# A two-layer vision tower on one core: first-layer queries and keys split and copied apart, gray image moved, spare products removed

### What does this kernel compute?

```
gray  = 0.2989 r + 0.587 g + 0.114 b
edge  = (|conv(gray, scharr_x)| + |conv(gray, scharr_y)|) / 2
h = edge                                    # (8, 256, 256)
h = h + attention0(layernorm(h))            # 16 heads of 16, softmax(q k^T / 4) v
h = h + layernorm(h) @ ternary(W).T
h = h + attention1(layernorm(h))            # 64 random features a head, linear attention
h = h + gated_ffn(layernorm(h))             # 704 hidden, 8-bit fake quantisation, scales over all images
```

### Which lines change?

The first layer's queries (first half of `qkf[0]`, `parts[0]`) and keys (second half) get their own rounding, splitting and copying; the queries' three VectorE instructions run before the second layer's `split_max`, the keys' after `normalise`. SyncE copies all parts of the queries and then all of the keys. `gray` runs before the last normalisation of an earlier image on VectorE, and `gray_red` after two exponentials and not six on ScalarE. At the first image the column reads come after the stack copies and the edge products of the second image after the row scores. The spare products before row scores become 30 at the first image (8 before), 16 at the last (as before), and none at the others (8 before); 20 before the second image's edge products go.

```diff
+PIECES = (2, 1)
+def piece(L, k):
+    width = 4 // PIECES[L]
+    return slice(width * k, width * k + width)
...
-            def stack_part(b, L, pi):
+            def part_ready(b, L, k, pi):
                 if pi == 0:
-                    sp.wait_ge(high[L], b + 1)
+                    sp.wait_ge(high[L], b * PIECES[L] + (k + 1))
                 else:
-                    sp.wait_ge(rest[L], b * 3 + (1 + pi))
-                for row in ROWS_OF_PART[pi]:
-                    if L == 0:
-                        stack0(0, row, pi)
-                    else:
+                    sp.wait_ge(rest[L], (b * PIECES[L] + k) * 3 + (1 + pi))
+            def stack_queries_keys(b):
+                for qk in range(2):
+                    for pi in range(PARTS):
+                        part_ready(b, 0, qk, pi)
+                        for row in (ROWS_OF_PART, KEY_ROWS_OF_PART)[qk][pi]:
+                            stack0(qk, row, pi)
+            def stack_features(b):
+                for pi in range(PARTS):
+                    part_ready(b, 1, 0, pi)
+                    for row in ROWS_OF_PART[pi]:
                         stack1(row, pi)
-                if L == 0:
-                    for row in KEY_ROWS_OF_PART[pi]:
-                        stack0(1, row, pi)
...
-                    else:
+                    elif not first(i + 2):
                         read_columns(i + 3)
                 if here[2]:
-                    for pi in range(PARTS):
-                        stack_part(i + 2, 0, pi)
+                    stack_queries_keys(i + 2)
+                    if here[3] and first(i + 2):
+                        read_columns(i + 3)
...
-            def split_high(b, L):
-                dve.wait_ge(high[L], b + 1)
-                v.tensor_tensor(qkf[L][:], qkf[L][:], parts[L][:, 0], ALU.subtract).then_inc(rest[L], 1)
+            def split_high(b, L, k):
+                dve.wait_ge(high[L], b * PIECES[L] + (k + 1))
+                v.tensor_tensor(qkf[L][:, piece(L, k)], qkf[L][:, piece(L, k)], parts[L][:, 0, piece(L, k)],
+                                ALU.subtract).then_inc(rest[L], 1)
...
+                if here[2]:
+                    gray(i + 2)
+                if here[-2]:
                     norm_apply(i - 2, 3)
                     largest(i - 2)
                 if here[2]:
-                    gray(i + 2)
...
                     query_max(i - 1, 1)
+                if here[1]:
+                    split_high(i + 1, 0, 0)
+                    split_middle(i + 1, 0, 0)
+                    split_low(i + 1, 0, 0)
+                if here[-1]:
                     split_max(i - 1, 1)
                 if here[0]:
                     normalise(i, 0)
                 if here[1]:
-                    split_high(i + 1, 0)
-                    split_middle(i + 1, 0)
-                    split_low(i + 1, 0)
+                    split_high(i + 1, 0, 1)
+                    split_middle(i + 1, 0, 1)
+                    split_low(i + 1, 0, 1)
...
                 if here[-1]:
-                    softmax_exp(i - 1, range(0, 6))
+                    softmax_exp(i - 1, (0, 1))
                 if here[1]:
                     gray_red(i + 1)
...
+                if here[-1]:
+                    softmax_exp(i - 1, range(2, 6))
...
                     biased(i, 0, 0)
+                    high_parts(i, 0, 0)
...
                     biased(i, 0, 1)
-                    high_parts(i, 0)
+                    high_parts(i, 0, 1)
...
-                    if isinstance(b, int) and b == 1:
-                        keep_busy(edges[:, 0, :], 20)
                     pe.wait_ge(columns_in, b * N_COLS + N_COLS)
...
                         if first(b):
-                            keep_busy(dst[:, 0, :], 8)
+                            keep_busy(dst[:, 0, :], 30)
                         if last_image(b):
                             keep_busy(dst[:, 0, :], 16)
-                        if not first(b) and not last_image(b):
-                            keep_busy(dst[:, 0, :], 8)
                         pe.wait_ge(stack_in[0], b * N_STACK[0] + N_STACK[0])
...
-                if here[1]:
+                if here[1] and not first(i):
                     conv(i, 1, 0)
-                if here[1]:
                     conv(i, 1, 1)
...
                     row_scores(i, 0, (6, 7))
+                if here[1] and first(i):
+                    conv(i, 1, 0)
+                    conv(i, 1, 1)
```

More of the change, by code:

```diff
@@ L453, in step @@
                 if here[0]:
-                    for pi in range(PARTS):
-                        stack_part(i, 1, pi)
+                    stack_features(i)
                 if here[3]:
@@ L668, in values, with split_middle, split_low @@
                 v.tensor_tensor(va[L][:, :, :, 0:HD], src, bias, ALU.add).then_inc(v_done[L], 1)
-            def split_high(b, L):
-                dve.wait_ge(high[L], b + 1)
-                v.tensor_tensor(qkf[L][:], qkf[L][:], parts[L][:, 0], ALU.subtract).then_inc(rest[L], 1)
[L675 to L681, removed]
+            def split_high(b, L, k):
+                dve.wait_ge(high[L], b * PIECES[L] + (k + 1))
+                v.tensor_tensor(qkf[L][:, piece(L, k)], qkf[L][:, piece(L, k)], parts[L][:, 0, piece(L, k)],
+                                ALU.subtract).then_inc(rest[L], 1)
+            def split_middle(b, L, k):
+                dve.wait_ge(rest[L], (b * PIECES[L] + k) * 3 + 1)
+                v.tensor_copy(parts[L][:, 1, piece(L, k)], qkf[L][:, piece(L, k)]).then_inc(rest[L], 1)
+            def split_low(b, L, k):
+                dve.wait_ge(rest[L], (b * PIECES[L] + k) * 3 + 2)
+                v.tensor_tensor(parts[L][:, 2, piece(L, k)], qkf[L][:, piece(L, k)], parts[L][:, 1, piece(L, k)],
+                                ALU.subtract).then_inc(rest[L], 1)
             def split_max(b, L):
@@ L822, in step @@
                 if here[-1]:
-                    split_high(i - 1, 1)
+                    split_high(i - 1, 1, 0)
                 if here[1]:
@@ L830, in step @@
                 if here[-1]:
-                    split_middle(i - 1, 1)
-                    split_low(i - 1, 1)
+                    split_middle(i - 1, 1, 0)
+                    split_low(i - 1, 1, 0)
                 if here[-2]:
@@ L898, in biased, with high_parts @@
                                  scale=0.25 if qk == 1 and L == 0 else 1.0).then_inc(qk_f32[L], 1)
-            def high_parts(b, L):
-                act.wait_ge(qk_f32[L], b * 4 + 4)
-                a.activation(parts[L][:, 0], qkf[L][:], ACT.Copy).then_inc(high[L], 1)
+            def high_parts(b, L, k):
+                act.wait_ge(qk_f32[L], b * 4 + piece(L, k).stop)
+                a.activation(parts[L][:, 0, piece(L, k)], qkf[L][:, piece(L, k)], ACT.Copy).then_inc(high[L], 1)
             def max_rows(b, L):
@@ L1006, in step @@
                     biased(i - 1, 1, 1)
-                    high_parts(i - 1, 1)
+                    high_parts(i - 1, 1, 0)
                 if here[-2]:
```

### Where does the old version spend its time?

The page is one execution under the profiler, slowest core; times in us unless marked ns, Lnnn a source line. Parts: engine busy times, 40 slices in busy tenths (PEclk is TensorE's granted clock), DMA queues, the critical chain, the costliest instruction groups (busy, mean ns, idle before and its releaser), DMA issues. The chain is left out here.

```text
span 522.9 us, 10421 instructions
## 1 busy us (share of the span) xinstructions
PE 453.3 (87%) x4041; PEld 299.6 (57%) x4041; DVE 392.1 (75%) x729; ACT 246.7 (47%) x329; POOL 67.9 (13%) x119
## 2 busy tenths in 40 slices
PE   5887898789899899989989999998997787878775
PEld 1353366557577567757656775765675554433354
DVE  1355895947996998799699879969967356289977
ACT  1120364174457347445734744563373422258593
POOL 6000101010111102011110201111010010013300
PEclk9997789899999999999999999999999998999999
DMA  3779325156415605541670552144050050000004
GB/s 112 183 155 310 101 71 137 60 124 154 116 50 147 164 33 123 139 127 36 145 178 30 122 135 71 30 94 124 1 124 3 1 121 3 0 2 0 0 21 140
DMA packets 45091, 48.26 MB, mean 92 GB/s; under 512 B 5634, under 2 KB 38148, under 8 KB 45060
## 3 DMA queue, kind: packets, MB, share of 16 engines
q1 hardware_dynamic: 45006, 47.78, 35.5%
q10 hardware_dynamic: 54, 0.05, 0.0%
HBM read 18.03 MB, written 4.21 MB: 43 GB/s over the span
## 5 line engine op out<-in xcount | busy, mean ns | idle before, releaser
L700 DVE TENSOR_REDUCE negm<-score 128x4 f32<-128x1024 f32 x64 | 75.7, 1218 | 17.1 <-PE score L1128 16.0
L913 ACT ACTIVATE pt<-score 128x1024 f32<-128x1024 f32 x64 | 62.1, 1025 | 14.4 <-PE score L1159 13.6
L1083 PE MATMUL bank<-xt,wqkv 128*128 128x256 f32 x256 | 62.4, 393 | 1.6 <-ACT xt L884 1.6
L1083 PEld LDWEIGHTS bank<-xt,wqkv 128*128 128x128 f32 x256 | 47.8, 194 | 14.6 <-issue 7.7
L1128 PE MATMUL score<-ks,qs 96*128 96x256 bf16 x256 | 38.7, 285 | 15.1 <-DMA ks<-parts 7.7
L530 POOL TENSOR_TENSOR hb<-h,bproj 128x512 f32<-128x512 f32 x16 | 20.4, 1273 | 210.5 <-DVE h L744 134.3
L896 ACT ACTIVATE qkf<-bank,bqk 128x256 f32<-128x256 f32 x64 | 26.7, 467 | 30.1 <-PE bank L1083 30.1
L1159 PE MATMUL score<-qs,ks 99*128 99x256 bf16 x256 | 36.4, 280 | 5.0 <-DMA qs<-mt 2.8
L1128 PEld LDWEIGHTS score<-ks,qs 96*128 96x128 bf16 x256 | 22.1, 100 | 30.3 <-DMA ks<-parts 11.2
L918 ACT ACTIVATE kp<-kp,small 128x1024 f32<-128x1024 f32 x16 | 18.4, 1149 | 44.2 <-DVE kp L715 44.2
L1142 PE MATMUL heads_out<-pt,va 128*32 128x256 f32 x512 | 35.6, 397 | 0.0
(11 more groups left out here) (171 smaller groups left out, 854.2 us busy)
## 6 DMA issues: line engine op xcount, KB each, us to landing
qks<-parts SPq DMA_DIRECT2D x48, 256.0 KB, 4.3
xin<-in_x SPq DMA_DIRECT2D x8, 768.0 KB, 5.1
columns<-padded_gray SPq DMA_DIRECT2D x24, 256.0 KB
qs<-parts SPq DMA_DIRECT2D x48, 128.0 KB, 2.5
ks<-parts SPq DMA_DIRECT2D x48, 128.0 KB, 2.5
padded_gray<-gpad SPq DMA_DIRECT2D x8, 258.0 KB, 2.6
out_h<-hall SPq DMA_DIRECT2D x8, 256.0 KB, 2.1
wqkv<-in_L_attn_w_qkv SPq DMA_DIRECT2D x1, 768.0 KB, 6.8
```

The source lines that it names most:

```text
L700: v.tensor_reduce(negm[0][:, t, n:n + 4], score[g % 2][:, :, :].rearrange("p a (b s) -> p (a b) s", b=2), AX.X, ALU.max, negate=True).then ...
L913: a.activation(pt[:, g % 4].rearrange("p h t s -> p h (t s)"), score[g % 2][:, :, :], ACT.Exp).then_inc(exp_done, 1)
L1083: last = mm(dst[:, c * S:(c + 1) * S], wqkv[L][:, kc, col:col + P], xt[:, kc, :], start=(kc == 0), stop=(kc == KC - 1))
```

### What were the times without the change?

| | before |
|---|---|
| median of 3 runs | 524.37 us |
| lowest and highest | 523.81 and 759.62 us |
| the profiled execution: its time / its span | 524.72 us / 522.9 us |
| granted TensorE clock, mean | 0.977 |
| PE busy | 453.3 us (87%) |
| DVE busy | 392.1 us (75%) |
| ACT busy | 246.7 us (47%) |
| POOL busy | 67.9 us (13%) |

### Faster or slower?

Run time went up by 0.89%.

The changed kernel is 0.9% slower: ratio to the kernel before 1.0089, 95% interval 1.0063 to 1.0115. Its median is 530.97 us (527.06 to 534.19, 20 runs) against 525.95 us of the kernel before in the same comparison. Images are numbered from 0, as in the code; "the first image" is image 0.

The account below looks back on a forecast made before the run. TensorE was taken to bound the middle of the run, VectorE close behind; 6.0 us from images 1 to 6 plus 2.0 us at the first image made 8.0 us, from 524.4 to 516.4 us, range 510.0 to 521.5.

Parts of the forecast that it names:

- At most 1.90 + 0.96 us of a step can go.: Middle step: eight unread products (1.90 us) and TensorE's wait for the last stack copy (0.96 us), 2.86 us at most.
- the slack: Middle step: VectorE lets TensorE come forward about 1.25 us, 0.46 at the first layer's projection plus 0.79 at the buffer refill.
- I take 1.0 us, in six images.: Images 1 to 6: 1.0 us gained a step, from 1.25 less three more VectorE instructions; 6.0 us in all.
- The spare products as pure cost: Middle images, before the row scores: eight products whose result nobody reads, counted as 1.90 us of TensorE time a step.
- The prediction's own way to the other side: VectorE's split queries delay row maxima and normalisation, about 0.5 us in six steps beyond break-even: 527 us; chance of slower 0.06.
- The first image, 2.0 us of gain: First image: row scores start about 3 us sooner with edge products and column reads behind them; 2.0 us kept.

### Why was the prediction wrong?

The main cause: the eight products that the change takes out of the middle images stood in a wait that stays. The second group of row scores needs a score buffer that VectorE frees, by subtracting a key maximum of the second layer, only at 227.59 us of the profiled execution, so TensorE now waits 2.36 us at that place, and behind the wait its granted clock falls in some images (0.62 over 4.30 us, 64 products in 1.93 us instead of 1.10). With only these products put back in images 2 to 6, the ratio went from 1.0089 (1.0063 to 1.0115) to 1.0008 (0.9982 to 1.0034): 0.8% of the 0.9% lost. With them back in image 1 too it was 1.0027 (1.0000 to 1.0053), which these intervals can't tell from 1.0008. And with the products left out of the kernel before, nothing else touched, that kernel became slower as well, ratio 1.0045 (1.0017 to 1.0074).

- **"At most 1.90 + 0.96 us of a step can go."** These are the eight products and the wait for the stack behind them. The wait for the stack went: the stack is there when TensorE comes. But the 2.86 us of both became 2.36 us of waiting for VectorE. The step of the prediction that failed is the slack: it took the projection's end and the refill of a score buffer after the row maxima as the only ties of TensorE to VectorE, 0.46 and 0.79 us of slack, 1.25 together. A third tie lies between them: from the projection's end VectorE runs the residual, the values, the statistics, the second key maximum and its subtraction without a gap, and only then is the second score buffer free. Before the change the subtraction ended at 226.32 + 1.23 = 227.55 us, and the first block of row scores began at 227.15 with its second half behind four products of the first, about half a microsecond later. That tie had next to no slack. The wait for the stack, ending at almost the same time, all but hid it: the trace of the kernel before puts 18.9 us of the row scores' waits (weight loads included) down to the stack's copies and 0.4 us, in two places, to this subtraction.
- **"I take 1.0 us, in six images."** In the profiled execution the four steps between the edge products of image 3 and those of image 7 took 184.96 us, more than the 184.29 us before, where the prediction had 4 us less. Steps without the slow stretch took 45.5 to 45.6 us instead of 45.9 to 46.4; steps with it took 46.9 to 47.0 us. Where the clock holds, the change is thus worth some 0.5 us a step, not 1.0. None of that comes from the products: with them put back in images 1 to 6 the same steps took 45.5 to 45.6 us as well.
- **The spare products as pure cost.** The prediction counted 1.90 us as a price and the clock at nothing. In the middle images the products cost nothing where they stood, and with them in place the clock stayed up. The Trainium skill's page "TensorE: Matmul & The Clock Gate", section "What's actually happening", says that the granted clock has two levels, 1.2 and 2.4 GHz, and that activity decides which; the rows here agree, 1.10 us at the full level and 1.93 us for the same 64 products behind the wait. The prediction's own way to the other side, VectorE's split queries delaying the row maxima (527 us), named another cause: in the middle the row maxima came some 0.36 us sooner, counted from the edge products, and not later.
- **The first image, 2.0 us of gain.** The row scores came forward by 3.60 us as argued (44.31 to 40.71), and all of it was given back before the edge products of image 2, which came 3.73 us later (82.00 to 85.73). SyncE's queue takes transfers in order: with the copies and column reads in the new order, the load of the projection's bias was issued 2.2 us later (1.2 of it by what stands in front, 1.0 by slower issues in between), VectorE stood idle 5.70 us until GpSimd had added that bias, and the split of image 1's queries stood ahead of image 0's normalisation. In the profiled executions of four kernels with the changed first image those edge products start at 85.6 to 86.9 us; with the first image put back, in two kernels, at 83.1 and 83.6; in the kernel before, with and without the eight products, at 82.0 and 82.2. So the new order at the start cost some 3 us there, and 0.9 to 1.6 us are left with the order put back, of which the split ahead of the normalisation and the clock are parts.
- **Image 1 hid this, by luck.** Its step, without the eight products, was 3.4 us shorter than before in the profiled execution (44.48 us for 47.90). Some 1.7 us of that is the clock, which there happened to hold behind a wait of 2.89 us for VectorE and had fallen in the kernel before (16 products in 3.62 us for 4.92). Another execution of the same program up to that point, with only the middle's products put back, took 47.2 us.
- **How much the first image cost in the median is not settled by one number.** With its order and its spare products put back alone, nothing measurable was gained (ratio 1.0093, 1.0060 to 1.0125, from five runs). Put back together with the products of images 2 to 6 it brought the ratio from 1.0008 to 0.9937 (0.9913 to 0.9962), 0.7%. Read in this order, middle first, the pieces add up, as they must: 0.6% gained by what is left, 0.7% lost at the start, 0.8% lost in the middle. In the other order they do not. That the clock behind the middle's waits depends on when they fall, and so swallows a gain at the start, would explain it, and so would the spread of few runs; neither was shown.
- **What was right:** that the rest of the change gains something. With the first image as before and the eight products kept in images 2 to 6 (image 1 without them), splitting queries and keys apart and computing the gray image sooner make the kernel 0.6% faster, 522.18 us against 525.62 us before. Which of these parts brings it, image 1's missing products included, was not tried.

### What carries over to other kernels?

Before a wait is counted as gain, list all that the waiting instruction needs, its output buffer's last reader included, and take the one that ends next, not only the one that the trace names: two waits that end within half a microsecond show as one. Spare products on TensorE are a cost only where TensorE would otherwise work; where it would wait, they were free here and held the clock, so try them out one place at a time. A single profiled execution can have the clock up or down at one place by chance: compare the same stretch in several traces before a difference is put down to the change. At the start of a pipeline, moving one copy forward in an ordered queue can move the later loads back: follow the last small load, not the one that was moved.

### What did the runs show of the hardware?

A wait of 2.36 us in a step in which TensorE is otherwise busy was enough for the granted clock to fall behind it, but not each time: in the profiled execution of the changed kernel waits of 1.86 to 2.36 us were followed by products of 1.81 to 1.93 us in three middle images and of 1.10 us in the two between. With waits of 0.63 us at that place the products took 1.10 us in all middle images of three kernels. In image 1's step, behind a wait of 2.88 or 2.89 us for VectorE, 16 products took 3.62 us in three of the eight profiled executions, the granted clock being at its full level, and 4.92 to 5.46 us in the other five. The time also spread with the clock: over the 20 runs of the changed kernel, the runs with a mean granted clock of 0.964 took 527.06 to 529.50 us, those of 0.950 and less 532.80 to 534.19 us.
